# U plus D of a stencil kernel summed by an accumulating DMA instead of by GpSimd and TensorE

**Profile.** The page is one execution under the profiler, slowest core; times in us unless marked ns, Lnnn a source line. Parts: engine busy times, 40 slices in busy tenths (PEclk is TensorE's granted clock), DMA queues, the critical chain, the costliest instruction groups (busy, mean ns, idle before and its releaser), DMA issues.

```text
span 682.1 us, 13345 instructions
## 1 busy us (share of the span) xinstructions
PE 635.0 (93%) x4145; PEld 490.4 (72%) x4145; DVE 588.7 (86%) x790; ACT 551.2 (81%) x1005; POOL 593.8 (87%) x588
## 2 busy tenths in 40 slices
PE   2168999999999999999999999999999999999994
PEld 2026777777887777777888777877887777877782
DVE  4948599989999999998899889998898989998875
ACT  4446787888898888888889888888889888888864
POOL 1526899999999999999999999999999999999961
PEclk9979999999999999999999999999999999999998
DMA  7885314332333323332234323333233332333122
GB/s 313 247 251 188 131 48 139 140 129 89 123 139 139 125 94 135 139 139 94 107 137 139 139 92 123 139 139 111 99 128 139 139 114 102 138 139 137 23 121 92
DMA packets 29153, 90.28 MB, mean 132 GB/s; under 512 B 7721, under 2 KB 8272, under 8 KB 24400
## 3 DMA queue, kind: packets, MB, share of 16 engines
q1 hardware_dynamic: 28848, 89.55, 37.3%
q10 hardware_dynamic: 288, 0.52, 0.4%
HBM read 51.74 MB, written 38.31 MB: 132 GB/s over the span
## 4 chain that ended last, share of the span: by engine, by line
PE 83%; DVE 4%; POOL 4%; SPq 3%; DMA 3%; ACT 2%; issue 1%; DVEq 0%; ACTq 0%; POOLq 0%
PE x_ps L540 43%; PE x_ps L588 15%; PE y_ps L578 14%; PE y_ps L580 7%; PE x_ps L561 2%; DMA comb_dram<-staged 2%; DMA c_yp<-in_L_cond_B_grid_dram 1%; PE y_ps L514 1%; POOL C L323 1%; SPq L193 1%; SPq L196 1%; POOL c_c L278 1%; DVE Z L733 1%; POOL Yp L328 1%; DVE U L738 1%
## 5 line engine op out<-in xcount | busy, mean ns | idle before, releaser
L323 POOL TENSOR_TENSOR C<-f,W 128x1024 f32<-128x1024 f32 x64 | 152.0, 2375 | 0.0
L328 POOL TENSOR_TENSOR Yp<-u,c_yp 128x1024 f32<-128x1024 f32 x64 | 152.0, 2375 | 0.0
L475 ACT ACTIVATE xbT<-xT,comb 128x512 f32<-128x512 f32 x124 | 82.2, 710 | 61.5 <-PE y_ps L580 61.4
L578 PE MATMUL y_ps<-comb,hT 128*128 128x512 f32 x256 | 131.1, 594 | 0.8 <-ACT hT L478 0.8
L786 DVE SCALAR_TENSOR_TENSOR g<-y_ps,rstd,beta 128x512 f32<-128x512 f32 x128 | 90.2, 747 | 44.5 <-POOL rstd L335 44.1
L588 PE MATMUL x_ps<-xT,downT 128*128 128x512 f32 x256 | 115.2, 593 | 0.7 <-ACT xT L456 0.7
L580 PEld LDWEIGHTS y_ps<-wide,xbT 128*128 128x128 f32 x512 | 64.2, 140 | 67.4 <-issue 67.4
L321 POOL TENSOR_TENSOR U<-U,D 128x512 f32<-128x512 f32 x64 | 81.7, 1277 | 19.0 <-DVE U L738 19.0
L456 ACT ACTIVATE xT<-x_ps 128x512 f32<-128x512 f32 x128 | 76.7, 600 | 26.0 <-PE x_ps L540 25.9
L772 DVE SCALAR_TENSOR_TENSOR y_ps<-y_ps,neg_mean,gamma 128x512 f32<-128x512 f32 x128 | 90.2, 750 | 4.3 <-ACT spent L436 4.3
L733 DVE TENSOR_TENSOR Z<-u_ps,c_z 128x1024 f32<-128x1024 f32 x64 | 78.0, 1219 | 13.6 <-ACT u_ps L380 10.9
(11 more groups left out here) (101 smaller groups left out, 1283.3 us busy)
## 6 DMA issues: line engine op xcount, KB each, us to landing
f<-in_x_dram SPq DMA_DIRECT2D x32, 1024.0 KB, 4.8
out_dram<-g SPq DMA_DIRECT2D x64, 512.0 KB, 2.8
comb<-comb_dram SPq DMA_DIRECT2D x32, 258.0 KB, 2.6
comb_dram<-staged SPq DMA_DIRECT2D x18, 258.0 KB, 2.8
c_xp<-in_L_cond_B_grid_dram SPq DMA_DIRECT2D x1, 1024.0 KB, 4.9
c_xm<-in_L_cond_A_grid_dram SPq DMA_DIRECT2D x1, 1024.0 KB, 6.9
c_yp<-in_L_cond_B_grid_dram SPq DMA_DIRECT2D x1, 1024.0 KB, 8.9
c_ym<-in_L_cond_A_grid_dram SPq DMA_DIRECT2D x1, 1024.0 KB, 11.0
```

Source lines behind the costliest of these rows:

```text
L323: pool.tensor_tensor(out=C[:, h, :, :], in0=f[:, k, :, J], in1=W[:, :, :], op=ALU.mult).then_inc(s["c_done"], 1)
L328: pool.tensor_tensor(out=Yp[:, h, :, 0:n], in0=u[:, k, :, lo:lo + n], in1=c_yp[:, :, lo:lo + n], op=ALU.mult).then_inc(s["y_done"], 1)
L475: act.activation(xbT[:, c, :], xT[:, c, :], ACT.Identity, bias=comb[:, k, DD + c:DD + c + 1]).then_inc(s["xb_ready"], 1)
L578: pe.matmul(y_ps[t][:, :], hT[:, t * P:t * P + P], comb[:, k, 0:DD], start=True, stop=False, skip_group_check=True)
```

**Timings so far.**

- median of 3 runs: 683.38 us (682.99 to 684.07)
- the profiled execution's own time: 683.92 us
- its span in the trace: 682.1 us
- TensorE busy: 635.0 us, 93%
- GpSimd busy: 593.8 us, 87%
- VectorE busy: 588.7 us, 86%
- ScalarE busy: 551.2 us, 81%
- DMA queue of SyncE: 89.55 MB, 37.3% of 16 DMA engines
- chain that ended last: TensorE 83%, VectorE 4%, GpSimd 4%

**Reference program.**

```python
Af = A_grid[None] * f[:, None]
Bf = B_grid[None] * f[:, None]
gradv_Af = _grad(Af[:, 0], 1) + _grad(Af[:, 1], 2)
gradvv_Bf = (_grad2(Bf[:, 0], 1) + _grad2(Bf[:, 1], 2)
             + _grad(_grad(Bf[:, 2], 2), 1) + _grad(_grad(Bf[:, 2], 1), 2))
x = maximum(f + (-gradv_Af + gradvv_Bf * 0.5) * dt[:, None, None], 0.0)

hidden = gelu(x @ down_W.T + down_b)                  # 512 -> 128
hidden = hidden @ expert_W[id].T + expert_b[id] + domain_emb[id]
y = hidden @ up_W.T + up_b + x                        # 128 -> 512
out = layer_norm(y) * ln_gamma + ln_beta
```

**Change tried.** Each half's `U += D` is one DMA that accumulates, 512 KB from `D` to `U` in the core's own memory, issued by GpSimd. GpSimd's `tensor_tensor` on half of `U` and TensorE's transposes of `D` go. TensorE takes `U` after `C` and the ghost columns and waits there for the DMA. The reduction that fills the edge column of `D` moves ahead of `U` on VectorE, and the one for the ghost column gets a semaphore of its own; GpSimd makes `de_part` earlier and `yg_part` later.

```diff
@@ GpSimd, products(b, k, h)
-                    pool.wait_ge(s["edges_done"], (b - 1) * 2 + (h + 1))
+                    pool.wait_ge(s["edge_done"], (b - 1) * 2 + (h + 1))
-                pool.tensor_tensor(out=yg_part[:, h, :, :], in0=u[:, k, :, e4], in1=c_yghost[:, h, :, :], op=ALU.mult)
+                pool.tensor_tensor(out=de_part[:, h, :, :], in0=u[:, k, :, e3], in1=c_dedge[:, h, :, :], op=ALU.mult).then_inc(s["de_ready"], 1)
...
-                pool.tensor_tensor(out=de_part[:, h, :, :], in0=u[:, k, :, e3], in1=c_dedge[:, h, :, :], op=ALU.mult).then_inc(s["edge_parts"], 1)
...
-                inner = slice(P, H) if h == 0 else slice(0, P)
+                if known(b):
+                    pool.wait_ge(s["ghost_done"], (b - 1) * 2 + (h + 1))
                 pool.wait_ge(s["xp_done"], n + 1)
                 pool.wait_ge(s["d_done"], n + 1)
-                pool.tensor_tensor(out=U[:, h, :, inner], in0=U[:, h, :, inner], in1=D[:, h, :, inner], op=ALU.add)
+                pool.wait_ge(s["edge_done"], n + 1)
+                pool.tensor_tensor(out=yg_part[:, h, :, :], in0=u[:, k, :, e4], in1=c_yghost[:, h, :, :], op=ALU.mult).then_inc(s["yg_ready"], 1)
+                pool.dma_start(U[:, h, :, :].rearrange("p t j -> p (t j)"), D[:, h, :, :].rearrange("p t j -> p (t j)"),
+                               accum_op=ALU.add).then_inc(u_added[h], 16)
@@ TensorE, stencil(b, k, h)
-                    if c in (0, 3):
-                        for t in range(T):
-                            add(D[:, h, t, loc], (t - 1) % T, shift_up if t == 0 else ident)
...
-                    for t in range(T):
-                        add(U[:, h, t, loc], (t - 1) % T, shift_up if t == 0 else ident)
...
+                    if c % 2 == 0:
+                        pe.wait_ge(u_added[h], (b + 1) * 16)
+                    for t in range(T):
+                        add(U[:, h, t, loc], (t - 1) % T, shift_up if t == 0 else ident)
                     if c % 2 == 0:
                         pe.wait_ge(s["y_done"], n + 1)
@@ VectorE, row_terms(b, k, h)
+                dve.wait_ge(s["de_ready"], n + 1)
+                dve.tensor_reduce(edge, de_part[:, h, :, :], AX.X, ALU.add).then_inc(s["edge_done"], 1)
                 dve.tensor_tensor(out=U[:, h, :, :], in0=u_ps[:, :, :], in1=c_xp[:, :, J], op=ALU.mult).then_inc(s["xp_done"], 1)
...
-                dve.wait_ge(s["edge_parts"], n + 1)
-                dve.tensor_reduce(ghost, yg_part[:, h, :, :], AX.X, ALU.add)
-                dve.tensor_reduce(edge, de_part[:, h, :, :], AX.X, ALU.add).then_inc(s["edges_done"], 1)
+                dve.wait_ge(s["yg_ready"], n + 1)
+                dve.tensor_reduce(ghost, yg_part[:, h, :, :], AX.X, ALU.add).then_inc(s["ghost_done"], 1)
```

More of the change, by code:

```diff
@@ L120, in stencil_adapter_kernel @@
                  "comb_ps_ready comb_sb_ready border_step ghosts_ready idx_step rows_ready "
-                 "picks_ready u_ready u_ps_ready z_done zcol_done d_done ym_done xp_done edge_parts edges_done xm_done uv_done y_done "
+                 "picks_ready u_ready u_ps_ready z_done zcol_done d_done ym_done xp_done de_ready yg_ready edge_done ghost_done xm_done uv_done y_done "
                  "x_ready x_taken xb_ready h_ready hid_ready y_ready mean_done squares_done g_done ve_done rstd_ready out_ready")
@@ L125, in stencil_adapter_kernel @@
         f_in = [sem(f"f_in{k}") for k in range(2)]
+        u_added = [sem(f"u_added{h}") for h in range(2)]
         comb_in = [sem(f"comb_in{k}") for k in range(2)]
@@ L734, in row_terms @@
                 dve.tensor_tensor(out=Ym[:, h, :, 1:H], in0=u_ps[:, :, 0:H - 1], in1=c_ym[:, :, H * h:H * h + H - 1], op=ALU.mult).then_inc(s["ym_done"], 1)
+                ghost, edge = (Ym[:, h, :, 0:1], D[:, h, :, 0:1]) if h == 0 else (Yp[:, h, :, H - 1:H], D[:, h, :, H - 1:H])
+                dve.wait_ge(s["de_ready"], n + 1)
+                dve.tensor_reduce(edge, de_part[:, h, :, :], AX.X, ALU.add).then_inc(s["edge_done"], 1)
                 if isinstance(b, int) and n == 0:
@@ L740, in row_terms @@
                 dve.tensor_tensor(out=u_ps[:, :, :], in0=u_ps[:, :, :], in1=c_xm[:, :, J], op=ALU.mult).then_inc(s["xm_done"], 1)
-                dve.wait_ge(s["edge_parts"], n + 1)
-                ghost, edge = (Ym[:, h, :, 0:1], D[:, h, :, 0:1]) if h == 0 else (Yp[:, h, :, H - 1:H], D[:, h, :, H - 1:H])
-                dve.tensor_reduce(ghost, yg_part[:, h, :, :], AX.X, ALU.add)
-                dve.tensor_reduce(edge, de_part[:, h, :, :], AX.X, ALU.add).then_inc(s["edges_done"], 1)
+                dve.wait_ge(s["yg_ready"], n + 1)
+                dve.tensor_reduce(ghost, yg_part[:, h, :, :], AX.X, ALU.add).then_inc(s["ghost_done"], 1)
                 dve.wait_ge(s["d_done"], n + 1)
-                dve.wait_ge(s["edges_done"], n + 1)
+                dve.wait_ge(s["edge_done"], n + 1)
                 dve.wait_ge(s["xm_done"], n + 1)
```

**After the run.** Slower: a run takes 2.5% more time than it did.

The kernel takes 701.19 us (median of 4 runs, 699.58 to 702.22) where the kernel before takes 683.45 us: a ratio of 1.0254, with a 95% interval of 1.0234 to 1.0275. It is 17.7 us slower; 20 us faster was forecast.

The account below looks back on a forecast made before the run. TensorE was taken as the bound, GpSimd close behind; 28 us off TensorE gives about 655 us, part of which may stay with GpSimd's issues, so 663 us was expected, range 654 to 690 us.

Parts of the forecast that it names:

- TensorE is the bound ... its period could fall by 0.88 us, and 32 images by 28 us.: TensorE, steady loop: full at 19.05 us an image; dropping two groups of D's transposes, 0.44 us each, could save 28 us.
- Of its period that leaves 15.9 us, plus two DMA issues.: GpSimd, per image: 19.05 less 2.55 (sums) and 0.59 (waits), plus two issues, gives 17.9 to 18.5 us.
- The 19.0 us of waiting for VectorE's `U`: GpSimd's idle time ahead of the 64 sums, which the forecast said can shrink; 0.59 us an image taken off.
- The estimate of one issue, 1.0 to 1.3 us: GpSimd: one DMA issue guessed at about a sum's time, 1.0 to 1.3 us, with no profile row to show it.
- VectorE has the same work in another order.: VectorE, steady loop: its work was taken to stay the same, only reordered; no cost was given.
- The DMA has about 6 us; a plain store lands in 2.8 us, twice that is just in time.: Between the sum's old start and TensorE's need of U: about 6 us for the accumulation to land, judged enough.
- The strongest way to slower: 8 us to land, or an issue of 2 us, ... about a microsecond in every image, which gives 700 us.: Slow landing or long GpSimd issue makes TensorE wait, giving 700 us; slower by over 0.2% in all had chance 0.22.

**Why the prediction was wrong.**

**The main cause.** The change took time from TensorE, where the next bound lay directly underneath, and added to that bound. VectorE and GpSimd hand work to each other in a ring: the norm's last step `g`, the products up to `U`, then GpSimd's sum, `C` and `rstd`, for which the next `g` waits. In the kernel before it took 9.46 us a half, 18.9 us an image, against TensorE's 19.05 us. GpSimd's own work with no wait for another engine was hardly shorter, about 18.8 us, an estimate from the gaps in the traces. With D's transposes alone taken from the kernel before, TensorE's busy time fell by 26 us and the kernel's only by 5.8: 683.3 to 677.5 us, at 9.45 us a half. With the DMA the ring takes 9.76 us a half, and twice that, 19.5 us, is the period measured for an image. That cost 12.7 us over the 55 halves of the loop, and 5.35 us were lost in the first images.

**Why the ring grew.** On GpSimd a sum of 1.23 us became a DMA issue that holds the engine for 1.2 us: an even trade. The growth came from what was put in another order for it. `yg_part`, a small operation of GpSimd that had stood ahead of `D`, outside the ring, came in and added 0.23 us with the longer hand-over ahead of it; on VectorE the edge's reduction came in ahead of `U`, 0.07 us. With `yg_part` alone moved into the ring of the kernel before, and no DMA, that kernel took 688.3 us, 5.0 us more, at 9.64 us a half. With the DMA and its wait left out of the changed kernel, and all else kept, it took 651.8 us, 49 us less (one run): the issue's 1.2 us is a full link of the ring, as the sum was. That the DMA's traffic slowed the other engines is not seen: VectorE's `U` took 1216 ns against 1213 before, ScalarE's `W` 1244 against 1233.

**"TensorE is the bound ... its period could fall by 0.88 us, and 32 images by 28 us."** The size was right: 18.17 us an image was forecast, and without the DMA it is 18.10 us. That it would show in the time was wrong. TensorE at 100% said what bound the kernel, not by how much, and the next bound was 0.15 us away.

**"Of its period that leaves 15.9 us, plus two DMA issues."** This is the step that failed. It worked out GpSimd's period by itself, an image's 19.05 us less the two sums and the waits, plus two issues, set it beside TensorE's 18.17 us, and took the longer of the two for the period. The 19.0 us of waiting for VectorE's `U` (0.59 us an image) were counted as time to be had, though that wait is a link of the ring and grew to 27.3 us. What the runs showed in its place is a ring through both engines of 19.52 us an image, where 17.9 to 18.5 us had been worked out.

The sum for GpSimd alone was short too. The estimate of one issue, 1.0 to 1.3 us, held (1.2 us), and makes the sum 18.4 us. With the two small norm operations (`var_eps` and `rstd`) moved ahead of `C`, so that GpSimd waited for hardly anybody, the changed kernel took 693.6 us and an image 19.30 us, 19.1 of them GpSimd's own. Of the 0.7 us between, 0.46 are gaps of 0.23 us behind `D` in each half, which the forecast had taken off as waiting. About 0.1 us more is `D` waiting once an image for GpSimd's own edge column of `Z`, since `de_part` no longer stands between them, and 0.1 us is the sums, taken off at their recorded 1.277 us where the next operation starts 1.23 us behind. So even with that ring out of the way GpSimd, level with the kernel before's 19.05 us, would have left no gain worth the name.

**"VectorE has the same work in another order."** True of the work, and beside the point: order is what a ring is made of, and here all of the 0.3 us came from order.

**"The DMA has about 6 us; a plain store lands in 2.8 us, twice that is just in time."** Right for the loop. The accumulation lands in 4.8 us at the median, beside loads of the images and stores that take no longer than before (4.8 us, and 2.7 against 2.8). TensorE waited for it for 3.7 us in all, 2.9 of them once in the first images, where one landing took 10.3 us. The 16 DMA engines went from 35% to 63% busy, and from 120 to 640 us TensorE never waited for an accumulation.

**"The strongest way to slower: 8 us to land, or an issue of 2 us, ... about a microsecond in every image, which gives 700 us."** Apart from the one landing neither happened, and the kernel is slower all the same: the 700 us came by another way. The sum was wrong as well, since a microsecond on top of TensorE's 18.17 us gives 19.17 us, some 687 us and not 700. The forecast looked for one large cost, where 0.3 us a half was enough.

What stays open: 5.35 us of the 17.7 are lost before the ninth half. The 2.9 us wait for the late landing lies there, but no run isolates it. No run had the DMA without the two operations that came into the ring with it, so that a ring with the issue alone would be as long as the one before is read from the trace. Nor did a run separate the issue from the transfer: the one without the DMA left out both, and that it is the issue rests on the trace, where GpSimd doesn't wait for the landing and TensorE hardly does.

**What to carry to other kernels.**

Before taking work from the engine that is full, walk the ring of the others: start at an instruction that waits, follow what released it until the same instruction comes round, and compare that period with the full engine's. The smaller of the work removed and the distance between the two is all that can be won. A DMA issued from GpSimd is work of GpSimd: here it cost as much as the half-tile sum that it replaced, and a small operation placed behind the ring's wait cost nearly its full length in every half. An engine's idle time isn't all to be had: part of it may be a gap behind its own last result. Moving a small operation out of a ring needs a look at its other inputs too: of three such moves here one gave 7.6 us, and two only traded one wait for another.

**What the runs showed of the hardware.**

The issue of an accumulating DMA of 512 KB is recorded on GpSimd with 0.93 us, and delays what follows by 1.2 us. The landing comes at 4.8 us at the median, against 2.8 us for a plain store of the same size in the kernel before. The Trainium skill, page "Perfetto Trace Analysis", section "DMA Instruction — SWDGE (GPSIMD)", says that the recorded interval of such a DMA ends when its descriptors are made and not when the data has moved; the trace agrees, with 0.93 us on the engine against 4.8 us to landing.

The instruction behind the issue looks longer than it is. `C` has a mean of 2692 ns in the changed kernel and 2375 ns before; where the small `var_eps` stands behind the issue instead, `C` has 2386 ns, and `var_eps` 0.52 us in place of 0.2. In the changed kernel `C`'s record starts 0.28 us before the issue's ends (416.02 and 416.30 us) and overlaps it, so that time belongs to the wait behind the issue. The overlap goes on to the next one: `var_eps`, there behind `C`, is recorded with 0.49 us and starts 0.35 us before `C`'s end. From `C`'s end to that of `var_eps` it is 0.14 us, and 0.16 in the kernel before, so the records got longer and the work didn't.

An operation of GpSimd that waits for GpSimd's own result starts some time behind it: the sum 0.15 us behind `D` in the kernel before with the norm's operations moved, and `yg_part` 0.23 us behind `D` in the changed kernel with the same move.
